# A quantised layer's rounding steps moved between VectorE, ScalarE and GpSimd

## The chip, the cores and the metric

The kernel runs on one core of one Trainium2 chip. The metric is the time of one execution on the device, in microseconds (us). The engines are named as the profile names them: PE is TensorE (matmuls), PEld its weight loads, DVE is VectorE, ACT is ScalarE, POOL is GpSimd, SP is SyncE, which here only issues the transfers.

## The reference, cut to what matters

Four gated layers of attention and feed-forward work on x (8 batches of 128 positions, 128 wide); `x = x + tanh(g) * layer(layernorm(x))` each time. The change lies in the feed-forward of the second layer, which is quantised:

```python
def act_qdq(x):                      # one scale for the whole tensor
    scale = jnp.maximum(jnp.max(jnp.abs(x)) / 32767.0, 1e-12)
    return jnp.clip(jnp.round(x / scale), -32768.0, 32767.0) * scale

x = act_qdq(x)
up = act_qdq(x @ lpbq_dequant(w_up).T)        # w_up, w_gate: 384 x 128
gate = act_qdq(x @ lpbq_dequant(w_gate).T)
sig = fixed_qdq_u16(jax.nn.sigmoid(gate))     # steps of 1/65536
gate = act_qdq(gate * sig)
o = act_qdq(gate * up)
return o @ lpbq_dequant(w_down).T             # w_down: 128 x 384
```

Each `act_qdq` needs the largest magnitude over all 1024 positions and all columns before its first element can be rounded, so the layer has four such barriers in a row.

## The kernel before, in words

Every activation stays in SBUF (on-chip memory). One batch is a tile of 128 partitions by 128 elements. The work is cut into stages; a stage has an item per batch, per expert or just one. The table `PLACE` (lines 87 to 134) gives each item its place in one global order, written out by hand. Each engine has a loop over that order and issues its own part of a stage, strictly in that order; semaphores join the engines. `Chain.do` issues an instruction that raises a semaphore, `Chain.sync` waits for the last one. PSUM results live in eight banks which `Banks` hands out in turn. `WARM` inserts matmuls on the matrix engine whose results nothing reads.

The stages around the change, in their order:

- `f1_t`, `f1_scale`: x normalised and transposed (`zT`); the maximum of x is spread over the partitions by a matmul (`global_max`, line 1407), and VectorE rounds x in two halves of 512 columns: L1673 multiplies by 1/scale and adds the constant MAGIC (12582912.0), L1675 takes it away again, which leaves whole numbers (`xq`). GpSimd fills `vAw` (the tile `late`) in this stage, L716 and L718, for the attention that follows.
- `f1_up`, six items: TensorE computes up and gate, ScalarE copies each bank out (L1139), VectorE takes the maximum of each piece (L1685).
- `f1_gate`: VectorE works out the scales of up and gate (`scale_of`, line 1413, whose last step is L1420). VectorE then makes gate's integers in the four pieces of `CUTS` (512, 1024, 1024 and 512 columns), L1693; ScalarE takes the sigmoid and rounds it, L1262 and L1264; VectorE multiplies and takes the maximum of each piece, L1699 and L1701. GpSimd makes up's integers (`uq`, int16, inside the tile `phase`) in three pieces of 1024, L723.
- `scale_rows`, GpSimd only: some rows are multiplied by the gates (L688), a weight by a gain (L691), and the selector matrices `sel` are filled (L692 to L702), which the last layer needs.
- `ctx_kv`, items 1 to 6: keys and values of the context for later layers; TensorE computes them, ScalarE copies them out (L1139 on `stage_f`). `split2`: ScalarE (L1185) and GpSimd (L665) split the third layer's weights in a high and a low part; four of its items lie between `f1_scale` and the end of `f1_gate`, the last one (item 7) behind the sixth `ctx_kv`. `split_out` (L1191, L672) does the same with other weights of half that size.
- `f1_prod`: scale of gate*sigmoid; ScalarE makes its integers, L1268, in the four pieces; VectorE multiplies them with `uq` (L1713) and takes the maxima (L1715).
- `f1_out`: the last scale; the product `o` is encoded in four groups of two batches, 128x768 each, with MAGIC added and taken away. VectorE does both steps for groups 0 and 2 (L1726, L1728); for 1 and 3 ScalarE does the first (L1273) and VectorE the second (L1728).
- `f1_down`, eight items: TensorE multiplies with w_down (L963), VectorE adds to x (L1733) and takes the norm's statistics; then x's next normalisation (`x2_z`), its transposition (`x2_t`) and the next attention (`a_kv`, `a_stack`) begin, interleaved.

Of the kernel before, what the change touches and what calls it, by code (L numbers as in the profile page):

```python
# [10 lines left out]
ALU = mybir.AluOpType  # L11
ACT = mybir.ActivationFunctionType
# [261 lines left out]
def gated_stack(nc, t):  # L274
    order = schedule()
    with ExitStack() as ctx:
# [147 lines left out]
        magic = sb("magic", [P, 1])  # L424
        primer = sb("primer", [P, 1])
# [165 lines left out]
        def _(pool):  # L591
# [7 lines left out]
            for stage, b in order:  # L599
# [107 lines left out]
                elif stage == "f3_route" and b == 0:  # L707
                    loaded(pool, "l3")
                    pool.wait_ge(sem("tg_ready"), 1)
                    ch.do(pool.tensor_tensor(bs2g[:, :], bs2[:, :], tg[:, 7:8], ALU.mult), sem("bs2g_ready"))  # L710
                    pool.wait_ge(sem("b16_high"), 1)
                    ch.do(pool.tensor_tensor(b16[:, 1, :], b32[:, :], b16[:, 0, :], ALU.subtract), sem("b16_ready"))
                elif stage == "f1_scale":

                    banks.filled(pool, "w1", 0, "u")
                    ch.do(pool.memset(vAw[:, :, :], 0.0))  # L716
                    ch.sync()
                    ch.do(pool.memset(vA[:, :, :, DA:DA + 1], 1.0), sem("vA_ones"))  # L718
                elif stage == "f1_gate":

                    pool.wait_ge(sem("scale_gate"), 1)
                    for k in range(3):
                        ch.do(pool.tensor_scalar(uq[:, k * 1024:(k + 1) * 1024], up[:, k, :], col(q_inv, "up"), None, ALU.mult), sem("up_whole"))  # L723
                elif stage == "x0_back":

                    pool.wait_ge(sem("hv_ready"), b + 1)
                    ch.do(pool.tensor_tensor(hr[:, b, :], hv[:, b, :], mhalf[:, :], ALU.pow), sem("hr_ready"))
# [8 lines left out]
        def _(pe):  # L736
# [19 lines left out]
            for stage, b in order:  # L756
# [202 lines left out]
                elif stage == "f1_down":  # L959
                    pe.wait_ge(sem("o_ready"), b // 2 + 1)  # L960
# [162 lines left out]
        def _(act_):  # L1123
# [17 lines left out]
            for stage, b in order:  # L1141
# [114 lines left out]
                elif stage == "f1_gate":  # L1256
# [3 lines left out]
                    for k, (lo, hi) in enumerate(CUTS):  # L1260
# [3 lines left out]
                        ch.do(A(sig32[:, lo:hi], sgf[:, lo:hi], ACT.Copy, scale=65536.0), sem("sig_rounded"))  # L1264
                elif stage == "f1_prod":
# [3 lines left out]
                elif stage == "f1_out":  # L1269
                    act_.wait_ge(sem("scale_out"), 1)  # L1270
                    for g in (1, 3):
                        o = sg[:, :, g * 2 * P:(g + 1) * 2 * P]
                        ch.do(A(o, o, ACT.Identity, bias=magic[:, :], scale=col(q_inv, "out")), sem("out_rounded"))  # L1273
# [69 lines left out]
        def _(dve):  # L1343
# [83 lines left out]
            for stage, b in order:  # L1427
                if stage == "setup":
# [8 lines left out]
                    ch.do(v.memset(magic[:, :], MAGIC))  # L1437
                    ch.do(v.memset(stats[:, :, :, 6:8], 0.0))
# [277 lines left out]
                elif stage == "f1_out":  # L1716
# [4 lines left out]
                    for g in range(4):  # L1721
                        o = sg[:, :, g * 2 * P:(g + 1) * 2 * P]
                        if g % 2:
                            dve.wait_ge(sem("out_rounded"), g // 2 + 1)
                        else:
                            ch.do(ts(o, o, col(q_inv, "out"), MAGIC, ALU.mult, ALU.add))  # L1726
                            ch.sync()
                        ch.do(ts(o, o, -MAGIC, None, ALU.add), sem("o_ready"))  # L1728
# [105 lines left out]
```

## Time and profile before

| | |
|---|---|
| time of the runs shown | 461.71, 459.0, 460.81 us; median 460.81 |
| the profiled execution | 457.6 us, its span 455.5 us |
| mean granted clock of TensorE | 0.982 of 2.4 GHz |
| busy: PE, DVE, ACT, POOL | 409.0, 380.9, 317.9, 235.6 us |
| instructions | 11768 |

The span is the time from the first to the last instruction of that execution. Busy time is what an engine's own instructions cover. An instruction's record begins when the engine takes it up; where it has to stand still after that, the record is longer, so two instructions of the same form that differ in length are worth a look. Consecutive instructions of one engine overlap a little in the records (some 0.1 us).

### The profile page before, as it was taken

The numbers are of one execution on the slowest core, as the hardware profiler recorded it, in microseconds if no ns is written. First come the engines' busy times: TensorE is split into PE (matmuls) and PEld (weight loads), VectorE is DVE, ScalarE is ACT, GpSimd is POOL, SyncE is SP. The second block draws the span as 40 slices with busy tenths as digits, with TensorE's granted clock in tenths as the row PEclk, the third lists the DMA queues.
The fourth block names the chain that finished last, engine by engine and source line by source line (L and its number), as shares of the span: only waits on it lengthen the run. The fifth ranks groups of instructions, "written<-read, shape, count | busy, mean of one in ns | idle before, by whom it ended". The sixth has DMA issues, their size and how long they took to land.

```text
span 455.5 us, 11768 instructions
## 1 busy us (share of the span) xinstructions
PE 409.0 (90%) x4345; PEld 263.4 (58%) x4345; DVE 380.9 (84%) x1061; ACT 317.9 (70%) x670; POOL 235.6 (52%) x325
## 2 busy tenths in 40 slices
PE   3688998899999969929999999999989999999995
PEld 2655544566666634508566777776656666767442
DVE  7558999978889987988978998999998789898643
ACT  3478869565554457823999999877467579999360
POOL 7336789766676673963365611255675655202000
PEclk9999999999999999977999999999999999999898
DMA  7860000660000000000000000000000000000001
GB/s 230 238 45 20 1 2 1 209 145 2 2 1 0 2 0 1 1 0 1 1 3 3 2 4 3 3 2 2 1 0 2 2 2 1 4 2 3 0 1 47
DMA packets 26004, 11.31 MB, mean 25 GB/s; under 512 B 16358, under 2 KB 22876, under 8 KB 25948
## 3 DMA queue, kind: packets, MB, share of 16 engines
q1 hardware_dynamic: 25948, 10.56, 9.3%
q8 instruction: 36, 0.59, 0.5%
q14 instruction: 20, 0.16, 0.1%
HBM read 10.03 MB, written 0.52 MB: 23 GB/s over the span
## 4 chain that ended last, share of the span: by engine, by line
PE 46%; DVE 35%; issue 6%; ACT 6%; POOL 5%; DMA 1%; DVEq 0%; SPq 0%; ACTq 0%
PE psum L741 13%; PE psum L927 5%; PE psum L914 3%; PE psum L913 3%; PE psum L912 3%; DVE stats L1357 3%; DVE qs L1752 3%; POOL work L678 3%; DVE z L1365 2%; PE psum L1022 2%; DVE work L1638 2%; PE psum L1112 2%; PE psum L1008 2%; DVE at L1650 2%; PE psum L1064 2%
## 5 line engine op out<-in xcount | busy, mean ns | idle before, releaser
L597 POOL TENSOR_TENSOR rstd<-mv,mhalf 128x1 f32<-128x1 f32 x88 | 48.9, 559 | 109.1 <-DVE mv L1359 108.5
L678 POOL TENSOR_TENSOR work<-work 128x512 f16<-128x512 f32 x64 | 74.7, 1190 | 33.4 <-ACT work L1200 33.4
L741 PE MATMUL psum<-maskT,identb 128*128 128x512 bf16 x226 | 65.0, 384 | 1.9 <-DVE t L1560 1.9
L1752 DVE TENSOR_REDUCE qs<-psum 128x4 f16<-128x512 f32 x96 | 59.6, 687 | 3.9 <-PE psum L1022 3.7
L1139 ACT ACTIVATE phase<-psum 128x1024 f16<-128x1024 f16 (+2 forms) x60 | 51.0, 878 | 8.5 <-PE psum L741 6.4
L1250 ACT ACTIVATE work<-psum 128x512 f32<-128x512 f32 x64 | 37.0, 594 | 23.1 <-PE psum L914 21.1
L1200 ACT ACTIVATE work<-work 128x512 f16<-128x512 f32 x64 | 38.7, 627 | 20.3 <-DVE work L1638 14.6
L1316 ACT ACTIVATE phase<-psum 128x512 f32<-128x512 f32 x96 | 50.2, 632 | 0.6 <-PE psum L741 0.2
L927 PE MATMUL psum<-wout,work 128*128 128x128 f16 x768 | 47.9, 219 | 2.6 <-POOL work L678 2.6
L927 PEld LDWEIGHTS psum<-wout,work 128*128 128x128 f16 x768 | 44.6, 98 | 8.4 <-POOL work L678 4.8
L912 PE MATMUL psum<-zTh,split 128*128 128x512 f16 x128 | 48.5, 379 | 0.3 <-POOL zTl L683 0.3
L913 PE MATMUL psum<-zTl,split 128*128 128x512 f16 x128 | 48.5, 379 | 0.0
L914 PE MATMUL psum<-zTh,split 128*128 128x512 f16 x128 | 48.5, 379 | 0.0
L1638 DVE TENSOR_TENSOR work<-work,psum 128x512 f32<-128x512 f32 x64 | 41.5, 678 | 6.6 <-PE psum L914 3.3
L1650 DVE SCALAR_TENSOR_TENSOR at<-psum,gate,at 128x128 f32<-128x128 f32 x112 | 31.2, 340 | 4.5 <-PE psum L927 4.5
L1139 ACT ACTIVATE zT<-psum 128x128 f32<-128x128 f32 x64 | 18.0, 291 | 22.2 <-PE psum L754 21.7
L741 PEld LDWEIGHTS psum<-maskT,identb 128*128 128x128 bf16 x226 | 21.3, 101 | 17.8 <-DVE t L1560 2.9
L659 POOL TENSOR_SCALAR_AFFINE_SELECT phase<-phase 128x512 f32<-128x512 f32 x32 | 19.3, 631 | 14.3 <-ACT phase L1316 14.3
L741 PE MATMUL psum<-phase,late 128*32 128x128 f32 x768 | 26.0, 276 | 0.2
L1365 DVE TENSOR_SCALAR z<-x,mv,rstd 128x128 f32<-128x128 f32 x64 | 24.5, 390 | 1.6 <-POOL rstd L597 1.5
L665 POOL TENSOR_TENSOR split<-stage_f,split 128x512 f16<-128x512 f32 x16 | 20.1, 1258 | 10.9 <-ACT split L1185 10.9
L741 PEld LDWEIGHTS psum<-phase,late 128*32 128x32 f32 x768 | 19.4, 109 | 4.2 <-ACT phase L1316 1.0
(338 smaller groups left out, 950.9 us busy)
## 6 DMA issues: line engine op xcount, KB each, us to landing
stage_f<-in_L_ffn_W_in SPq DMA_DIRECT2D x1, 2048.0 KB, 8.3
stage_f<-in_L_ffn_w SPq DMA_DIRECT2D x1, 2048.0 KB, 8.7
x<-in_x SPq DMA_DIRECT2D x1, 512.0 KB, 4.1
c<-in_ctx SPq DMA_DIRECT2D x1, 512.0 KB, 5.4
w<-in_L_ffn_W SPq DMA_DIRECT2D x2, 256.0 KB
out<-x SPq DMA_DIRECT2D x8, 64.0 KB, 1.6
phase<-in_L_ffn_w_up SPq DMA_DIRECT2D x1, 192.0 KB
phase<-in_L_ffn_w_gate SPq DMA_DIRECT2D x1, 192.0 KB
```

The costliest lines, as they stand in the source:

```text
L597: ch.do(pool.tensor_tensor(rstd[:, col:col + 1], mv[:, col, 1:2], mhalf[:, 0:1], ALU.pow), sem("rstd_ready"))
L678: ch.do(pool.tensor_tensor(hidl[:, n % 2, k, :], act[:, n % 2, k, :], hidh[:, n % 2, k, :], ALU.subtract), sem("hid_low"))
L741: return mm_(out, a, b_, start=True, stop=True)
L912: mm_(u, winh[stage[:2]][:, e, f:f + P], xh, start=True, stop=False)
L913: mm_(u, winh[stage[:2]][:, e, f:f + P], xl, start=False, stop=False)
L914: last = mm_(u, winl[stage[:2]][:, e, f:f + P], xh, start=False, stop=True)
L927: last = mm_(u[:, j * D:(j + 1) * D], h_[:, n % 2, k, j * P:(j + 1) * P], wout16[:, w_, e, k, :], start=(k == 0 and i == 0), stop=(k == 1 ...
L1139: ch.do(A(out, view(u), ACT.Copy), banks.freed(stage, b, name))
L1316: ch.do(A(pT[:, n % 2, j, :, :], u, ACT.Exp, scale=scale), banks.freed(stage, b, f"t{j}"))
L1638: ch.do(tt(act[:, n % 2, k, :], act[:, n % 2, k, :], u, ALU.mult), free_of(stage, b, f"g{k}"))
L1650: ch.do(stt(acc[:, bb, :], ps, s, acc[:, bb, :], ALU.mult, ALU.add), fr)
L1752: ch.do(v.tensor_reduce(groups(qs[:, b, :, 3 * DA:3 * DA + 1], 4)[:, j], u, AX.X, ALU.max, negate=True), free_of(stage, b, f"s{j}"))
```

## The change

Five edits, all around the quantised layer.

1. GpSimd's `vAw` fills wait until both halves of x are rounded.
2. `scale_rows` goes from place 247, behind `f1_gate`, to place 231, right behind `f1_scale`. All places between move up by one, which changes no other order.
3. up's integers are made by ScalarE, in three pieces with the same scale, behind the sigmoids and ahead of `ctx_kv`'s evictions.
4. The second step of the encoding of groups 1 and 3 is done by ScalarE with a new constant column `unmagic` (-MAGIC); VectorE only encodes groups 0 and 2. The matmuls of `f1_down` wait for the semaphore of their group's engine.
5. The scratch area for dynamic transfers is set to 4096 bytes.

```diff
-    "f1_gate": [243], "scale_rows": [247], "f1_prod": [252], "f1_out": [253],
+    "f1_gate": [244], "scale_rows": [231], "f1_prod": [252], "f1_out": [253],
...
+        unmagic = sb("unmagic", [P, 1])
...
                 elif stage == "f1_scale":
                     banks.filled(pool, "w1", 0, "u")
+
+                    pool.wait_ge(sem("xq_ready"), 2)
                     ch.do(pool.memset(vAw[:, :, :], 0.0))
                     ch.sync()
                     ch.do(pool.memset(vA[:, :, :, DA:DA + 1], 1.0), sem("vA_ones"))
-                elif stage == "f1_gate":
-
-                    pool.wait_ge(sem("scale_gate"), 1)
-                    for k in range(3):
-                        ch.do(pool.tensor_scalar(uq[:, k * 1024:(k + 1) * 1024], up[:, k, :], col(q_inv, "up"), None, ALU.mult), sem("up_whole"))
...
                 elif stage == "f1_down":
-                    pe.wait_ge(sem("o_ready"), b // 2 + 1)
+                    pe.wait_ge(sem("o_odd" if b // 2 % 2 else "o_even"), b // 4 + 1)
...
                         ch.do(A(sig32[:, lo:hi], sgf[:, lo:hi], ACT.Copy, scale=65536.0), sem("sig_rounded"))
+
+                    for k in range(3):
+                        ch.do(A(uq[:, k * 1024:(k + 1) * 1024], up[:, k, :], ACT.Copy, scale=col(q_inv, "up")), sem("up_whole"))
...
                     for g in (1, 3):
                         o = sg[:, :, g * 2 * P:(g + 1) * 2 * P]
-                        ch.do(A(o, o, ACT.Identity, bias=magic[:, :], scale=col(q_inv, "out")), sem("out_rounded"))
+                        ch.do(A(o, o, ACT.Identity, bias=magic[:, :], scale=col(q_inv, "out")))
+                        ch.sync()
+                        ch.do(A(o, o, ACT.Identity, bias=unmagic[:, :]), sem("o_odd"))
...
+                    ch.do(v.memset(unmagic[:, :], -MAGIC))
...
-                    for g in range(4):
+                    for g in (0, 2):
                         o = sg[:, :, g * 2 * P:(g + 1) * 2 * P]
-                        if g % 2:
-                            dve.wait_ge(sem("out_rounded"), g // 2 + 1)
-                        else:
-                            ch.do(ts(o, o, col(q_inv, "out"), MAGIC, ALU.mult, ALU.add))
-                            ch.sync()
-                        ch.do(ts(o, o, -MAGIC, None, ALU.add), sem("o_ready"))
+                        ch.do(ts(o, o, col(q_inv, "out"), MAGIC, ALU.mult, ALU.add))
+                        ch.sync()
+                        ch.do(ts(o, o, -MAGIC, None, ALU.add), sem("o_even"))
...
-    nc = _bacc.Bacc("TRN2", target_bir_lowering=False, num_devices=1)
+    nc = _bacc.Bacc("TRN2", target_bir_lowering=False, num_devices=1, dynamic_dma_scratch_size=4096)
```

## Rows read from the trace of the kernel before

**Rows 1.** The page's chain of waits, shares of the span by engine

```profile
PE 46%; DVE 35%; issue 6%; ACT 6%; POOL 5%; DMA 1%; DVEq 0%; SPq 0%; ACTq 0%
```

**Rows 2.** The chain in order of time (start us, us, what)

```profile
167.21 10.62 PE psum L741 x24
```

**Rows 3.** VectorE's timeline (start us, us, what); L1675 by line (min/median/max ns)

```profile
165.04 1.57 DVE L1673 TENSOR_SCALAR c<-zT,q_inv 128x512 f32<-128x512 f32 x1
...
167.08 1.37 DVE L1673 TENSOR_SCALAR c<-zT,q_inv 128x512 f32<-128x512 f32 x1
...
L1675 DVE TENSOR_SCALAR c<-c x2: 428/472/516, 166.6 to 168.5; 128x512 f32<-128x512 f32 x2
```

**Rows 4.** VectorE: L1693 and L1699 by line, two single L1693 in the timeline

```profile
L1693 DVE TENSOR_SCALAR work<-phase,q_inv x4: 488/994/1609, 181.3 to 183.9; 128x512 int16<-128x512 f32 x2, 128x1024 int16<-128x1024 f32 x2
...
183.22 0.74 DVE L1693 TENSOR_SCALAR work<-phase,q_inv 128x1024 int16<-128x1024 f32 x1
...
183.88 1.25 DVE L1693 TENSOR_SCALAR work<-phase,q_inv 128x512 int16<-128x512 f32 x1
...
L1699 DVE SCALAR_TENSOR_TENSOR phase<-split,work x4: 683/1214/1354, 185.3 to 192.1; 128x512 f32<-128x512 int32 x2, 128x1024 f32<-128x1024 int32 x2
```

**Rows 5.** GpSimd's timeline, 165 to 199 us (in brackets: idle before it)

```profile
165.12 1.21 POOL L716 MEMSET late<- 128x1336 f32 x1
...
166.75 1.42 POOL L665 TENSOR_TENSOR split<-stage_f,split 128x512 f16<-128x512 f32 x1
...
179.04 1.16 POOL L665 TENSOR_TENSOR split<-stage_f,split 128x512 f16<-128x512 f32 x1 [4.69 <-ACT split L1185]
...
181.35 9.86 POOL L723 TENSOR_SCALAR phase<-phase,q_inv 128x1024 int16<-128x1024 f32 x3 [1.15 <-DVE q_inv L1420]
...
191.19 2.02 POOL L688 TENSOR_SCALAR rows<-rows,tg 128x128 f32<-128x128 f32 x3
...
194.75 1.09 POOL L695 TENSOR_SCALAR_AFFINE_SELECT sel<-sel 16x1024 f16<-16x1024 f16 x1
...
197.09 1.48 POOL L702 TENSOR_TENSOR sel<-sel 16x512 f16<-16x512 f16 x1
```

**Rows 6.** VectorE timeline at scale_of("prod") and the first two L1713

```profile
195.00 0.85 DVE L1420 TENSOR_TENSOR q_inv<-q_inv,q_unit 128x1 f32<-128x1 f32 x1
196.65 0.91 DVE L1713 TENSOR_TENSOR split<-work,phase 128x512 f32<-128x512 int16 x1 [0.41 <-ACT work L1268]
198.20 1.46 DVE L1713 TENSOR_TENSOR split<-work,phase 128x1024 f32<-128x1024 int16 x1
```

**Rows 7.** ScalarE timeline, 182 to 199 us

```profile
182.56 0.63 ACT L1264 ACTIVATE split<-split 128x512 int32<-128x512 f32 x1
...
183.34 1.15 ACT L1262 ACTIVATE split<-work,q_scale 128x1024 f32<-128x1024 int16 x1
...
188.88 2.53 ACT L1139 ACTIVATE stage_f<-psum 128x512 f32<-128x512 f32 x5
...
192.12 0.62 ACT L1185 ACTIVATE split<-stage_f 128x512 f16<-128x512 f32 x1
...
195.89 3.41 ACT L1268 ACTIVATE work<-phase,q_inv 128x512 int16<-128x512 f32 x4 [3.15 <-DVE q_inv L1420]
```

**Rows 8.** TensorE's timeline; busy PE, PEld, DVE, ACT, POOL and PEclk by windows

```profile
204.86 0.79 PE L741 MATMUL psum<-ident,mx 128*128 128x128 f32 x2 [8.94 <-DVE mx L1718]
...
208.00:218.00 10.00, 9.66 (x62) 8.45 (x63) 9.52 (x32) 4.67 (x17) 5.80 (x12) 0.87 0.01 2
```

**Rows 9.** Timelines of ScalarE, VectorE, TensorE, 206 to 218 us

```profile
206.66 1.95 ACT L1273 ACTIVATE split<-split,magic,q_inv 128x768 f32<-128x768 f32 x2 [7.35 <-DVE q_inv L1420]
...
207.44 1.28 DVE L1728 TENSOR_SCALAR split<-split 128x768 f32<-128x768 f32 x2
...
210.79 0.35 DVE L1733 SCALAR_TENSOR_TENSOR x<-psum,q_last,x 128x128 f32<-128x128 f32 x1
...
217.94 0.38 PE L1008 MATMUL psum<-ident,qs 128*128 128x128 f16 x4 [0.16 <-DVE ks L1382]
```

8 rows, old and new, of the table PLACE are left out of this document.

## The prediction

> **What bounds the kernel now.** I read the chain of waits first. Over the whole span TensorE has 46% of it and VectorE 35% [rows 1], so no one engine sets the time: each stage has to be read by itself. All the edits lie in the quantised layer, 165 to 211 us. There the chain by time gives TensorE one stretch, the 24 matmul passes of `f1_up` from 167.21 [rows 2]. Before that and behind it the chain is VectorE's, rounding, scaling and reducing, with ScalarE and short TensorE steps in between. So I then took VectorE's timeline, and beside it GpSimd's and ScalarE's, and looked for VectorE instructions that take longer than a twin of the same shape. I found eight of them here, each beside a GpSimd instruction.
>
> **What a collision costs.** The two L1673, 128x512, take 1.57 and 1.37 us [rows 3], while the first L1693, also 128x512, takes 0.49 us, ended before GpSimd had got going [rows 4]. The second L1673 ends at 168.45; less 0.49 it did its work from 167.96 on, just ahead of the recorded end (168.17) of the GpSimd subtraction L665 that began at 166.75 [rows 3, 5]. The first likewise worked from 166.12 on, and the memset L716 ends at 166.33. L1420 on one element takes 0.85 and ends at 195.85; the selector L695 ends at 195.84 [rows 5, 6]. So VectorE stands still until about 0.15 to 0.2 us before the GpSimd instruction's recorded end. By this kernel's rows that is a full stop, not a sharing of speed. The Trainium skill says the same (SBUF — State Buffer, section Who interferes with whom): whoever issues first holds the shared port pair and the other fully blocks; the trace agrees with the numbers above. I cite it for its second half: an instruction of VectorE with two SBUF inputs is also blocked, but only by a GpSimd instruction that reads SBUF. That speaks against the moved selectors, since it puts L1420 (two inputs) in danger from the subtractions they push back; I carry it as a rival.
>
> I count every edit in the times of the profiled execution, "gain" being how much earlier than in that trace an event comes.
>
> **Memsets behind the rounding of x.** L1673 then runs free: 165.04 + 0.49, then L1675 at 0.43 (its shorter record; the longer is 0.52) gives 165.99, against 167.16 now. TensorE starts `f1_up` 1.17 us earlier [rows 2, 3]. The second half of x is ready at about 166.85, before TensorE wants it (one 0.88 pair per matmul, 10.62/12, so two pairs after 166.04 is 167.8). What is late next is TensorE itself, whose 10.6 us are unchanged. Queued behind GpSimd's new wait are the memsets, the selectors, two L665 and two half-size ones: their readers (`a_kv`, `ctx_kv`) come over 10 us later. Gain 1.17; 0.9 if a subtraction ahead of the memsets still holds the first L1673 and L1675 keeps its 0.52; 1.25 at the most.
>
> **The selectors ahead of the gate.** L688 to L702 take 191.19 to 198.54, 7.35 us, of which L702 (1.48) spent about 0.5 waiting for VectorE [rows 5]. Memsets from 166.9 take 1.63 (165.12 to 166.75), then the selectors 6.7 to 7.35: 175.2 to 175.9. VectorE only reduces there (L1685, one input each), at TensorE's pace. Then two L665 (1.16 each) and two half-size ones (0.6 each, an estimate from L665): the last L665 of this group starts at 178.7 to 179.4 and lets go 1.0 us later, at 179.7 to 180.4. The gate's L1420 comes at 181.09 - 1.17 = 179.92. Cost 0 to 0.5; I take 0, since the selectors without their wait give the early end. What the edit removes: L1420 at 195.00 loses 0.69, L1713 loses 0.23 (0.91 against the 0.68 of a free L1699 of that size) and 0.25 (1.46 against L1699's 1.21) [rows 4, 6], 1.17 in all if nothing takes its place.
>
> **up's integers from GpSimd to ScalarE.** Three L723 of some 3.3 us each go (9.86) [rows 5]. While they ran, VectorE's L1693 took 0.49, 1.61, 0.74, 1.25 on pieces of 512, 1024, 1024, 512: the twins show 0.87 and 0.76 of waiting. The first L1699 took 1.35, its twin 0.68: 0.67 more [rows 4]. Together 2.3 us of VectorE. Not all of it comes through, as ScalarE's sigmoids feed L1699: their second piece starts at 183.34, when L1693 delivers it, where ScalarE's queue was free at 183.07 (L1264 from 182.56, 0.63, less the 0.1 by which the next one starts inside it) [rows 7], so ScalarE gains 0.27 only, and its second result comes at 185.35, when VectorE would like to read it at 185.1. VectorE's maximum of prod then comes 1.95 earlier (2.3 - 0.3), and scale_prod, with L1420 free, 2.6 earlier.
>
> But ScalarE now has the work. L1268 is the same form, f32 to int16, 3072 elements in four pieces, 3.41 [rows 7]; in three pieces, up to the start of the next instruction, 3.1 (2.9 to 3.4 by the same row). They start at 188.88 - 0.27 = 188.61 and end at 191.7. Behind them in the queue are six evictions of `ctx_kv`, 188.88 to 192.12 now, 3.03 without their 0.2 of waiting, and L1185 (0.5 to the next start): L1268 can start at 195.25 [rows 7]. VectorE has scale_prod at 195.89 - 2.6 = 193.3. So ScalarE is two us late, and L1268 starts only 0.64 earlier than now. This is the step where most of the freed time is lost.
>
> Then VectorE's L1713. The last L665 waits for that L1185 (ends 195.35), so it runs from 195.4 and lets go at about 196.35. L1713 wants to start at 195.25 + 0.76 = 196.0, and has two SBUF inputs: it waits 0.35 and ends at 197.05, against 197.56. Gain 0.5, and the second L1713 adds its 0.25: 0.76 at the end of the stage. With the first edit: 1.93. If that L665 doesn't hold it, 2.28.
>
> **Half of the output's encoding on ScalarE.** Two L1728 (1.28 with the pair beside them, 0.64 each) leave VectorE, which reaches L1733 at 209.65 instead of 210.79 [rows 9]; ScalarE gets two passes of 1.0. Its results are ready at 208.75 and 210.75, as seen from `f1_out`'s present place; TensorE wants the last pair of batches after 214. But TensorE bounds here: from 208 to 218 it is busy 9.66 of 10 us, at a mean clock of 0.87 [rows 8], and its first matmul still waits for VectorE's first two passes. So of 1.1 us on VectorE only the gap ahead of `a_stack` comes through: the 0.16 us in which TensorE waited for L1382 [rows 9]. Cover gone: if TensorE were at full clock from the start, up to 1.1. Bounds 0 to 1.1, I take 0.16, near the busy row.
>
> The constant `unmagic`, a memset of one column, lies in the setup before x has landed: 0. The smaller DMA scratch serves no instruction of the trace; only addresses move: 0, and I see no row that gives it either sign.
>
> **Sum.** 1.17 + 0.76 + 0.16 = 2.1 us. Behind 218 every engine's work is only shifted, no load is awaited, so it stays. The profiled execution took 457.6 us (span 455.5), 3.2 below the median of the runs shown, 460.81; I take the sum off both: 455.5 and 458.7.
>
> **Rivals.**
> A. TensorE's clock comes back sooner. TensorE idles 8.94 us before the last global maximum [rows 8]; the mean of 0.87 over 208 to 218 is 2.6 us at 1.2 GHz and the rest at 2.4, so the clock rises at 210.6, 5.7 us after the work began. A start two us earlier may find the rise at a different distance. The 2.4 us of `f1_down` at half clock cost 1.2; with half of that saved, and VectorE now ahead by 1.1 to use it: 2.1 + 0.7 = 2.8, so 458.0. For: the work began 5.7 us ahead of the rise, and some of it would fit in less. Against: nothing ties the rise to this change.
> B. New collisions and ScalarE later still. L1420 of the gate behind the pushed L665 (0.5), ScalarE's passes at 1.13 each (+0.3), the first edit at 0.9: 2.1 - 1.1 = 1.0, so 459.8. For: the estimated ends of GpSimd's queue straddle 179.92. Against: each is a small miss of its own.
> C. The gain is made and used up later, where TensorE is full: 0, so 460.8. For: TensorE is busy 97% from 208 to 218. Against: it starts earlier as well, and nothing fixed in time stands behind it.
> D. Slower: the clock stays low. The idle stretch grows to about 10 us. Each us of TensorE at 1.2 GHz costs 0.5. If the rise comes more than 4.2 us later, as seen from the start of work, than the present 5.7, the gain is gone; at 7 us, to the end of `a_kv`, it costs 3.5 and the result is 462.2. For: the stretch is the longest idle one of this part. Against: TensorE is as busy after it as now. The Trainium skill (TensorE: Matmul & The Clock Gate, What's actually happening) calls the window of observation free-running, so the rise may fall differently from execution to execution; one trace can't show that.
> E. ScalarE isn't late, because up's three passes and the evictions are done by 193.3: 1.17 + 2.6 + 0.5 = 4.3, so 456.5. Against: that asks for two us less than [rows 7] add up to.
>
> **Chances.** Forecast 0.50, A 0.14, B 0.15, C 0.10, D 0.07, E 0.04. Its own range is 458.0 to 459.5. The range given reaches up to 461.3, over B and C, and leaves out D's bad half; it reaches down to 456.4, over A and E, which are one spread. A measurement of this kernel tells some 0.5% (2.3 us) from no change, so the lines are at 458.5 and 463.1: the forecast lies just inside "same" and spreads over the line, giving 0.2 of its 0.50 to faster. Faster 0.2 + 0.14 + 0.04 = 0.38; slower, the worst half of D and what I can't see, 0.06; same 0.56.
>
> **What would show it.** L1673 twice at about 0.5 and `f1_up` 1.1 to 1.2 us earlier; L1693 at 0.49, 0.74, 0.74, 0.49; L1268 starting right behind L1185 with no idle time and the chain running through ScalarE in 188 to 196; L1713's first at about 1.0; TensorE without a gap from `f1_down` on although VectorE waits for PSUM. The prediction is wrong if L1268 still waits for VectorE, if `f1_down` starts less than 1.4 or more than 2.6 us earlier, or if what it gains isn't in the span.

## The result and the profile after

| | before | after |
|---|---|---|
| median of 20 runs | 460.59 us | 457.57 us |
| lowest to highest | 457.77 to 463.4 | 454.07 to 461.58 |
| ratio | | 0.9929, 95% interval 0.9909 to 0.9949 |
| profiled execution: span | 455.5 us | 458.3 us |
| busy DVE / ACT / POOL | 380.9 / 317.9 / 235.6 us | 374.3 / 322.6 / 223.8 us |

The change gained 3.0 us by the medians, 2.3 to 4.2 by the interval; 2.1 had been forecast. The profiled execution of the changed kernel was a long one: its first rounding pass of x began at 170.68 instead of 165.04, with all the difference ahead of the layer. So no time since the start of one trace is compared with one of another here. All positions are counted from the start of the first rounding pass of x (L1673 before, L1677 after) in the same trace.

This origin has one flaw. In the first trace of the changed kernel, and in e8's, TensorE was granted 1.2 GHz just ahead of it, and the time from the maximum of x (`mx`, L1663 before, L1667 after) to the first rounding pass took 1.78 and 1.77 us instead of 1.47. In these two traces every position reads 0.3 us too early against the others.

VectorE's timeline of the changed kernel (start us, us, what):

```profile
170.68 0.49 DVE L1677 TENSOR_SCALAR c<-zT,q_inv 128x512 f32<-128x512 f32 x1
...
172.64 1.20 DVE L1428 TENSOR_SCALAR q_step<-q_unit 128x2 f32<-128x2 f32 x1
...
186.06 2.21 DVE L1697 TENSOR_SCALAR work<-phase,q_inv 128x512 int16<-128x512 f32 x4
...
188.43 0.68 DVE L1703 SCALAR_TENSOR_TENSOR phase<-split,work 128x512 f32<-128x512 int32 x1
190.13 1.23 DVE L1703 SCALAR_TENSOR_TENSOR phase<-split,work 128x1024 f32<-128x1024 int32 x1 [0.29 <-ACT split L1262]
...
196.35 0.16 DVE L1708 TENSOR_REDUCE mx<-part 128x1 f32<-128x4 f32 x1
...
200.69 1.13 DVE L1717 TENSOR_TENSOR split<-work,phase 128x512 f32<-128x512 int16 x1 [1.89 <-ACT work L1269]
...
208.68 0.16 DVE L1722 TENSOR_REDUCE mx<-part 128x1 f32<-128x4 f32 x1
...
213.69 0.35 DVE L1734 SCALAR_TENSOR_TENSOR x<-psum,q_last,x 128x128 f32<-128x128 f32 x1
```

The gate passes and the same two maxima (of prod, and the last one) in VectorE's timeline of the kernel before:

```profile
181.29 3.84 DVE L1693 TENSOR_SCALAR work<-phase,q_inv 128x512 int16<-128x512 f32 x4
...
193.49 0.16 DVE L1704 TENSOR_REDUCE mx<-part 128x1 f32<-128x4 f32 x1
...
204.65 0.16 DVE L1718 TENSOR_REDUCE mx<-part 128x1 f32<-128x4 f32 x1
```

The rounding pass of 1.57 us [rows 3] takes 0.49. The four gate passes take 2.21 us; they took 3.84. The first L1703 takes 0.68 instead of 1.35 [rows 4], and the second now waits for a sigmoid (0.29). Then the new thing: VectorE waits 1.89 us for ScalarE before the first product. ScalarE's timeline of the same execution says why:

```profile
193.41 3.21 ACT L1265 ACTIVATE phase<-phase,q_inv 128x1024 int16<-128x1024 f32 x3
196.53 3.01 ACT L1137 ACTIVATE stage_f<-psum 128x512 f32<-128x512 f32 x6
199.39 0.66 ACT L1183 ACTIVATE split<-stage_f 128x512 f16<-128x512 f32 x1
199.91 3.43 ACT L1269 ACTIVATE work<-phase,q_inv 128x512 int16<-128x512 f32 x4
```

No gap: up's three passes, the six copies of `ctx_kv`, the weight copy, and only then prod's integers, which waited 3.15 us for VectorE before [rows 7]. The chain of waits in order of time, same trace, runs through just these:

```profile
187.97 1.05 ACT split L1260
...
194.45 2.17 ACT phase L1265 x2
196.62 2.91 ACT stage_f L1137 x6
199.53 0.52 ACT split L1183
200.05 0.62 ACT work L1269
200.69 1.15 DVE split L1717
```

TensorE's timeline of the same execution:

```profile
170.35 1.91 PE L739 MATMUL psum<-maskT,identb 128*128 128x512 bf16 x4
172.06 10.53 PE L739 MATMUL psum<-c,w8T 128*128 128x512 f32 x24
...
208.89 0.80 PE L739 MATMUL psum<-ident,mx 128*128 128x128 f32 x2 [9.71 <-DVE mx L1722]
...
212.22 4.04 PE L961 MATMUL psum<-w8T,split 128*128 128x128 f32 x30 [0.19 <-DVE split L1729]
...
220.84 0.38 PE L1006 MATMUL psum<-ident,qs 128*128 128x128 f16 x4
```

And the first `f1_down` matmuls of the kernel before, whose first `a_stack` is the last of [rows 9]:

```profile
208.19 4.72 PE L963 MATMUL psum<-w8T,split 128*128 128x128 f32 x30 [0.19 <-DVE split L1728]
```

`f1_up` begins 1.38 after the first rounding pass instead of 2.17. VectorE had delivered at 171.63; TensorE was still in four matmuls that nothing reads, at 1.2 GHz. `f1_down` begins at 41.54 (before: 43.15) and the first `a_stack` at 50.16 (before: 52.90). So the layer gained 2.74 us, of which 1.13 behind the start of `f1_down`. Counted from the maximum of x, `a_stack` comes at 51.95 instead of 54.37, a gain of 2.4. What follows `a_stack` is as long as before (237.4 and 237.5 us).

### The profile page after: what moved, and what is told of

It is laid out like the page before. It is cut to its first block, busy times and chain, and to the rows that moved or that the text cites. A ratio compares the mean times of both kernels' runs of the same rounds, so it can differ in the third digit from the quotient of the medians.

```text
span 458.3 us, 11770 instructions
## 1 busy us (share of the span) xinstructions
PE 410.3 (90%) x4345; PEld 264.0 (58%) x4345; DVE 374.3 (82%) x1060; ACT 322.6 (70%) x675; POOL 223.8 (49%) x322
## 4 chain that ended last, share of the span: by engine, by line
PE 49%; DVE 27%; ACT 11%; issue 6%; POOL 3%; DMA 2%; SPq 1%; DVEq 0%; ACTq 0%
PE psum L739 15%; PE psum L925 6%; PE psum L911 3%; PE psum L910 3%; PE psum L912 3%; DVE qs L1753 3%; POOL work L679 3%; DVE stats L1360 2%; PE psum L1020 2%; DVE z L1368 2%; PE psum L1006 2%; PE psum L1110 2%; DVE at L1654 2%; PE psum L1062 2%; DVE work L1642 2%
## 5 line engine op out<-in xcount | busy, mean ns | idle before, releaser
L666 POOL TENSOR_TENSOR split<-stage_f,split 128x512 f16<-128x512 f32 x16 | 18.9, 1180 | 18.6 <-ACT split L1183 18.6
```

## The experiments

Each kernel's own trace was read at the same points. Positions in us from the start of the first rounding pass; "stretch" is from the first `f1_down` matmul to the first `a_stack`; "low" is the time in the first 8 us of it that TensorE was granted 1.2 GHz (16 us times one minus the mean clock).

| kernel | f1_up | gate passes | max of prod | prod's integers | last max | f1_down | a_stack | stretch, low | ratio of runs (95%) |
|---|---|---|---|---|---|---|---|---|---|
| before | 2.17 | 16.25 | 28.45 | 30.85 | 39.61 | 43.15 | 52.90 | 9.75, 2.4 | 1 |
| after | 1.38 | 15.38 | 25.67 | 29.23 | 38.00 | 41.54 | 50.16 | 8.62, 1.0 | 0.9929 (0.9909-0.9949) |
| e0 after again | 1.00 | 15.25 | 25.54 | 29.10 | 37.86 | 41.41 | 50.09 | 8.68, 1.1 | 0.9949 (0.9929-0.9969) |
| e1 up on GpSimd | 1.00 | 15.27 | 27.48 | 29.18 | 37.48 | 41.02 | 49.66 | 8.64, 1.0 | 0.9916 (0.989-0.9942) |
| e2 encoding on VectorE | 1.00 | 15.27 | 25.55 | 29.12 | 37.88 | 41.42 | 51.18 | 9.76, 0.8 | 0.9928 (0.9903-0.9953) |
| e3 fills early | 2.18 | 16.22 | 26.51 | 30.08 | 38.85 | 42.39 | 50.97 | 8.58, 0.1 | 0.9917 (0.9889-0.9945) |
| e4 selectors late | 1.01 | 15.05 | 26.65 | 28.89 | 37.65 | 41.20 | 49.76 | 8.56, 0.8 | 0.9914 (0.9885-0.9942) |
| e5 encoding alone | 2.18 | 16.25 | 28.46 | 30.87 | 39.62 | 43.16 | 52.38 | 9.22, 2.2 | 0.9981 (0.9965-0.9998) |
| e6 up alone | 2.18 | 16.25 | 27.86 | 30.10 | 38.86 | 42.41 | 52.16 | 9.75, 0 | 0.995 (0.9928-0.9971) |
| e7 prod first | 1.00 | 15.25 | 25.54 | 27.43 | 35.73 | 39.27 | 48.58 | 9.31, 2.4 | 0.9882 (0.9856-0.9909) |
| e8 constant alone | 1.86 | 15.94 | 28.14 | 30.54 | 39.29 | 42.84 | 52.59 | 9.75, 0 | 0.9984 (0.9972-0.9997) |
| e9 clock kept | 1.00 | 15.24 | 25.53 | 29.09 | 37.86 | 41.10 | 51.63 | 10.53, 5.0 | 0.9919 (0.989-0.9947) |
| e10 both | 1.00 | 15.25 | 25.53 | 27.44 | 35.74 | 38.98 | 47.54 | 8.56, 0 | 0.9832 (0.9804-0.986) |
| e12 fills and encoding | 1.00 | 15.04 | 27.24 | 29.64 | 38.39 | 41.94 | 51.45 | 9.51, 2.9 | 0.9946 (0.9918-0.9975) |

The runs can't tell the six rows below "before" from each other. The positions repeat to 0.02 us where neither the kernels nor TensorE's clock ahead of them differ, but each row is one trace. So the verdicts rest on positions, and on the runs only for e7 and e10.

One more thing sets the runs apart: where TensorE's clock falls. Among runs with the same mean clock, 0.978 or 0.979, the median is 460.17 us for the kernel before (31 runs taken beside the experiments) and 457.56 for the changed one (9 of the 20 above): 2.6 us, close to what the layer gained.

### e0: the changed kernel again

No edit.

> The changed kernel once more, unaltered, for its own runs beside those of the experiments. In the trace used so far f1_up started 1.38 us after the first rounding pass, with TensorE at 1.2 GHz just before; in four relatives it started after 1.00 us with TensorE at 2.4 GHz. Theory: at 2.4 GHz it is 1.00 here as well, the layer up to the first a_stack takes 49.8 us (50.16 less 0.38, 52.90 in the kernel before). Rival (the 1.38 belongs to the kernel): 1.38 and 50.2.

1.00 and 50.09. So the theory's first half holds: 1.17 us is what the fills' wait gives, and the 1.38 was TensorE's slow clock in that one execution. The second half, 49.8, missed: of the 0.38 us only 0.13 are left at the gate passes and 0.07 at `a_stack`. One new collision took 0.20 of it, and it shows in VectorE's timeline of this run, where the gate's scale is worked out:

```profile
182.56 0.43 DVE L1419 TENSOR_SCALAR q_scale<-gmax,q_step 128x2 f32<-128x2 f32 x1
```

GpSimd's timeline of the same run, its last weight subtraction:

```profile
181.81 1.14 POOL L666 TENSOR_TENSOR split<-stage_f,split 128x512 f16<-128x512 f32 x1
```

The two elements take 0.43 instead of 0.23.

### e1, e4 and e12: up and the selectors, one, the other or neither

e1 gives up's passes back to GpSimd:

```diff
-                    for k in range(3):
-                        ch.do(A(uq[:, k * 1024:(k + 1) * 1024], up[:, k, :], ACT.Copy, scale=col(q_inv, "up")), sem("up_whole"))
+                elif stage == "f1_gate":
+                    pool.wait_ge(sem("scale_gate"), 1)
+                    for k in range(3):
+                        ch.do(pool.tensor_scalar(uq[:, k * 1024:(k + 1) * 1024], up[:, k, :], col(q_inv, "up"), None, ALU.mult), sem("up_whole"))
```

e4 puts the selectors back to their old place; e12 does both.

```diff
-    "f1_gate": [244], "scale_rows": [231],
+    "f1_gate": [243], "scale_rows": [247],
```

> The changed kernel with one edit undone: up's integers are made by GpSimd again. All times run from the start of the first rounding pass of x in the same trace. Theory (GpSimd's passes hold VectorE up, ScalarE's passes then hold up the prod stage): the four gate passes take 3.8 us again instead of 2.2, the maximum of prod comes at about 27.9 instead of 25.67, ScalarE starts prod's integers as soon as the scale is there, at some 29.6 (it waits for VectorE, not the reverse), against 29.23; so this edit alone is worth little, 0 to 0.5 us at the end of the stage and in the whole. Rival (ScalarE has room, the edit is what makes the kernel faster): without it prod's integers start 1.5 us or more later than 29.23 and the whole is 2 us slower than the changed kernel.

> The changed kernel with the selectors behind the gate again. GpSimd has nothing else in the gate stage now, so they run right after their place comes, at once behind the last weight subtraction, that is beside the gate's scale and its four passes. Theory: two or three of VectorE's gate passes or scale steps then take 0.3 to 0.9 us longer, together 1 to 2 us; as ScalarE is late by 1.5 us at prod, only the part that delays the first gate piece comes through: the whole loses 0.3 to 1.0 us. Rival (ScalarE's lateness hides all of it): within 0.2 us of the changed kernel.

> The changed kernel with both the up edit and the selector edit undone: the wait of the fills and the encoding are left. Theory (the selectors, behind GpSimd's up passes, again hold the prod scale and the first two products by 0.69, 0.23 and 0.25 us, but the 0.2 us by which a pushed weight subtraction held the gate's scale goes): f1_up at 1.00, the gate passes at 15.05 and 3.84 long, prod's integers at 29.7, the last maximum at 38.4, a_stack at 50.6, against 50.09 with all edits and 49.66 with only the up edit undone. Rival (the selector edit is worth nothing here either): a_stack at 49.7.

The position of the last maximum, which the clock behind it doesn't touch, makes a table of its own:

| last maximum | selectors late | selectors early |
|---|---|---|
| up on GpSimd | 38.39 (e12) | 37.48 (e1) |
| up on ScalarE | 37.65 (e4) | 37.86 (e0) |

Either edit alone pays, 0.91 and 0.74 us; both together 0.53. With the selectors early, moving up to ScalarE costs 0.38 us, where the expectation had it worth 0 to 0.5: its part of the gain on VectorE (maximum of prod at 25.54 instead of 27.48) is used up by ScalarE's queue, so that prod's integers start only 0.08 earlier than in e1, and the weight subtraction behind that queue then holds the first product for 0.44. e1's expectation had 29.6 for prod's integers; they came at 29.18, waiting for VectorE as it said. ScalarE's timeline of e1:

```profile
191.00 3.12 ACT L1142 ACTIVATE stage_f<-psum 128x512 f32<-128x512 f32 x6
194.01 0.62 ACT L1188 ACTIVATE split<-stage_f 128x512 f16<-128x512 f32 x1
197.31 3.41 ACT L1272 ACTIVATE work<-phase,q_inv 128x512 int16<-128x512 f32 x4 [2.68 <-DVE q_inv L1426]
```

And VectorE's:

```profile
183.40 3.84 DVE L1700 TENSOR_SCALAR work<-phase,q_inv 128x512 int16<-128x512 f32 x4
...
198.07 0.69 DVE L1720 TENSOR_TENSOR split<-work,phase 128x512 f32<-128x512 int16 x1 [0.40 <-ACT work L1272]
```

The gate passes are held again (3.84), but ScalarE has 2.68 us to spare, and the first product runs free (0.69 instead of 1.13), as the weight subtraction has long been done. e4's expected loss didn't come: VectorE was held as foreseen (two L1703 of 1.67 and 2.09 instead of 1.22), ScalarE's lateness hid that, and the 0.20 of the gate's scale came back: 0.2 us faster at the last maximum, 0.3 at `a_stack`. In e12, selectors late and up on GpSimd, the old collisions are back to the hundredth (0.85, 0.91, 1.46, as in [rows 6]) and its last maximum, 38.39, was expected at 38.4; its `a_stack` came 0.85 later than expected, for the reason of the next part.

### e2, e5 and e9: what paces f1_down

e2 undoes the encoding edit in the changed kernel. e5 has it alone in the kernel before, with `o_odd` and `o_even` as in the change:

```diff
-                        ch.do(A(o, o, ACT.Identity, bias=magic[:, :], scale=col(q_inv, "out")), sem("out_rounded"))
+                        ch.do(A(o, o, ACT.Identity, bias=magic[:, :], scale=col(q_inv, "out")))
+                        ch.sync()
+                        ch.do(A(o, o, ACT.Identity, bias=unmagic[:, :]), sem("o_odd"))
...
-                    for g in range(4):
+                    for g in (0, 2):
```

e9 leaves the encoding as the change has it and only works on TensorE's clock: 44 instead of 8 unread matmuls behind prod's maximum.

```diff
-    ("f1_out", 0): 8
+    ("f1_out", 0): 44
```

> The changed kernel with one edit undone: VectorE does the second step of all four groups of the output again. Theory A (VectorE paces the eight items of f1_down at 1.04 us each, a busy TensorE only follows): from the first f1_down matmul to the first a_stack takes 9.75 us as in the kernel before instead of 8.6, whatever TensorE's clock does, and the whole is 1.1 us slower. Theory B (TensorE bounds there and the 1.1 us came from its clock rising earlier in that one execution): with the clock low for about 1.6 us of f1_down the stretch stays at 8.6 to 8.8, and the whole loses 0.2 us.

> The kernel before with the encoding edit alone (and the constant and the scratch size that go with it). Theory (VectorE paces f1_down when TensorE's clock is up early, TensorE when it stays low): everything up to the last maximum is as in the kernel before (39.61 us after the first rounding pass); from the first f1_down matmul to a_stack 8.6 to 8.7 us where the clock is back within 1.7 us of the first f1_down matmul, up to 9.3 where it takes 3 us or more, against 9.75; whole 0.5 to 1.1 us faster. Rival (my recorded step: TensorE bounds whatever its clock): 9.6, whole 0.2 us faster.

> The changed kernel with 44 instead of 8 matmuls that nothing reads behind the global maximum of prod, so that TensorE idles 2 us instead of 9.7 ahead of the last maximum. Theory A (VectorE paces f1_down): the last maximum's two matmuls take 0.4 to 0.5 instead of 0.8 us and VectorE reads it 0.3 us sooner; from the first f1_down matmul to a_stack stays at 8.6 us. Whole 0.2 to 0.4 us faster. Theory B (TensorE's clock bounds there): that stretch falls to about 8.0 us as well, whole 0.9 us faster.

e2 lost 1.09 us by its stretch, 9.76 against 8.68, as theory A says. TensorE's timeline of e2 has a gap in it:

```profile
209.68 3.96 PE L961 MATMUL psum<-w8T,split 128*128 128x128 f32 x30 [0.19 <-DVE split L1730]
214.29 0.33 PE L752 MATMUL psum<-ident,z 128*128 128x128 f32 x1 [0.65 <-DVE z L1366]
```

The maximum was read 0.3 us sooner in e9, as expected. But its `f1_down` went as neither theory had it. Its 44 matmuls ended 2.15 us ahead of the last maximum's two. The clock fell 1.2 us after these two had begun, at 205.6, which is 1.8 us ahead of the first `f1_down` matmul, and stayed at 1.2 GHz for the first 5.0 us of `f1_down`. Busy times by windows of e9 (first column, after the length, PE; the third number from the end is TensorE's clock):

```profile
200.00:204.40 4.40, 2.28 (x11) 0.83 (x9) 4.26 (x6) 0.00 (x0) 0.00 (x0) 1.00 0.00 0
...
205.60:207.40 1.80, 0.83 (x3) 0.11 (x1) 1.70 (x5) 1.46 (x2) 0.00 (x0) 0.51 0.00 0
207.40:212.40 5.00, 4.95 (x23) 4.96 (x24) 3.95 (x12) 2.85 (x4) 1.53 (x3) 0.50 0.01 3
```

Its stretch was the longest of all, 10.53. Put in order, the stretch against the time at 1.2 GHz puts all traces in one order, one execution each:

| | low: 0 | 0.1 | 0.8 | 1.0 | 1.1 | 2.2 | 2.4 | 2.9 | 5.0 |
|---|---|---|---|---|---|---|---|---|---|
| second pass shared (new encoding) | 8.56 | 8.58 | 8.56 | 8.62, 8.64 | 8.68 | 9.22 | 9.31 | 9.51 | 10.53 |
| second pass on VectorE (old) | 9.75, 9.75 | | 9.76 | | | | 9.75 | | |

With the old encoding VectorE paces the stretch, 9.75 whatever the clock up to 2.4 us of 1.2 GHz. With the new one VectorE needs 8.6, and from about 1 us of low clock on TensorE paces it, at half a microsecond more for each one (8.1 + 0.5 x low fits the seven traces from 1.0 on to 0.07). So both theories were half right: the edit is worth 1.1 us where the clock is back early and 9.75 - 9.31 = 0.44 at 2.4 us of low clock, as in the trace of the kernel before. e5 alone shows that: 0.5 us in its positions, 0.0 to 0.4% in the runs (0.9981).

Busy times by windows, first 8 us of `f1_down`, columns as in [rows 8]. The changed kernel:

```profile
212.22:220.22 8.00, 8.00 (x55) 7.07 (x56) 7.47 (x26) 5.41 (x15) 5.12 (x11) 0.94 0.00 1
```

And e5, the encoding alone:

```profile
209.68:217.68 8.00, 8.00 (x52) 7.32 (x53) 7.15 (x26) 4.78 (x12) 4.68 (x10) 0.86 0.01 3
```

TensorE is "busy" 8.00 of 8 us in both, though by the table the first is near VectorE's 8.6 and the second is paced by TensorE.

### e3: the fills

```diff
-                    pool.wait_ge(sem("xq_ready"), 2)
```

> The changed kernel without the wait in front of GpSimd's two fills. Theory: the first rounding pass of x takes 1.57 us again (the fill starts just ahead of it), the second one meets what stands behind the fills, now a selector pass or row scaling, and f1_up starts 2.2 us after the first rounding pass began instead of 1.38; the whole loses 0.8 to 1.2 us. Rival (the two passes were slow for another reason): both stay at 0.5 us and nothing is lost.

`f1_up` at 2.18 against 1.00, the first rounding pass at 1.58 us again, the second at 0.58; `a_stack` 0.88 later. Of the 1.18, 0.2 isn't seen behind the gate, as the pushed subtraction misses the gate's scale then. VectorE's timeline of e3 at the first pass:

```profile
168.06 1.58 DVE L1675 TENSOR_SCALAR c<-zT,q_inv 128x512 f32<-128x512 f32 x1
```

GpSimd's, the fill beside it:

```profile
168.16 1.21 POOL L717 MEMSET late<- 128x1336 f32 x1
```

### e6 and e8: up alone, the constant alone

e6 is the kernel before with up's passes on ScalarE, ahead of its six copies:

```diff
-                elif stage == "f1_gate":
-                    pool.wait_ge(sem("scale_gate"), 1)
-                    for k in range(3):
-                        ch.do(pool.tensor_scalar(uq[:, k * 1024:(k + 1) * 1024], up[:, k, :], col(q_inv, "up"), None, ALU.mult), sem("up_whole"))
+                    for k in range(3):
+                        ch.do(A(uq[:, k * 1024:(k + 1) * 1024], up[:, k, :], ACT.Copy, scale=col(q_inv, "up")), sem("up_whole"))
```

e8 is the kernel before with the new constant, which nothing reads here, and the scratch size:

```diff
+        unmagic = sb("unmagic", [P, 1])
...
+                    ch.do(v.memset(unmagic[:, :], -MAGIC))
...
-    nc = _bacc.Bacc("TRN2", target_bir_lowering=False, num_devices=1)
+    nc = _bacc.Bacc("TRN2", target_bir_lowering=False, num_devices=1, dynamic_dma_scratch_size=4096)
```

> The kernel before with the up edit alone: ScalarE makes up's integers, nothing else changes, so GpSimd's selectors follow the last weight subtraction and run beside the gate. Theory (what VectorE gains ScalarE's queue takes back): the maximum of prod comes 1 to 2 us earlier than 28.45, prod's integers start at 30.2 to 30.5 against 30.85, the last maximum at 38.9 to 39.1 against 39.61; whole 0.5 to 0.7 us faster. Rival (the up edit carries most of the change's gain): prod's integers start 1.5 us or more earlier and the whole gains 1.5 us.

> The kernel before with the unused constant column and the smaller scratch area alone, which only move addresses. Theory: each interval of the layer is as before (52.90 us up to a_stack, or 52.9 less 0.0 to 0.1 by the clock), whole within 0.2%. Rival (addresses or the start-up matter; the change's runs gained 3.0 us where its layer gained 2.4 to 2.8): 0.3 us or more faster, in the part ahead of the layer.

e6's end is the theory's: prod's integers at 30.10, the last maximum 0.75 us earlier. Its maximum of prod came only 0.59 earlier and not 1 to 2, since the selectors now ran beside the gate (the pieces of 1024 took 1.67 and 2.09 there, as in e4). Its runs gained more than the layer, 0.5% (0.3 to 0.7%).

e8's positions gain 0.31, all in `f1_up` (1.86), but that is the flaw of the origin: the rounding pass began 0.31 us later by TensorE's slow clock, and the fill, which didn't wait for it, now began 0.23 ahead of it instead of 0.08 behind. Counted from the maximum of x, `a_stack` comes at 54.36 in e8 and 54.37 in the kernel before: the constant and the scratch size gained nothing in the layer.

Its runs lie at 0.9984, 0.03 to 0.28% faster, and their mean clocks say in what way. Ten of e8's 12 runs have a mean clock of 0.982 or more, with a median of 458.77 us; of the 32 runs of the kernel before beside it 6 have such a clock, with a median of 458.76. At the same clock there is no gain. The same holds in part for e6: 8 of its 9 runs have 0.982 or more. Why the clock fell less often in these runs stays open, and so does how much of the change's 3.0 us, beyond the layer's 2.4 to 2.8, comes from it.

### e7 and e10: ScalarE's order

In ScalarE's queue alone, the six copies and the weight copy go behind prod's integers, into the 7.35 us in which ScalarE waits for the last scale [rows 9]. No other engine's order changes.

```diff
-            for stage, b in order:
+            mine = list(order)
+            late_ = [("ctx_kv", i) for i in range(1, 7)] + [("split2", 7)]
+            mine = [o for o in mine if o not in late_]
+            at_prod = mine.index(("f1_prod", 0)) + 1
+            mine[at_prod:at_prod] = late_
+            for stage, b in mine:
```

e10 has this and 40 unread matmuls at the place of e9's 44.

> The changed kernel, but in ScalarE's queue alone the last six copies of ctx_kv and the weight copy behind them come after prod's integers instead of before; GpSimd's last weight subtraction moves back with them. Theory (ScalarE's queue holds up prod): prod's integers start when their scale is there, 27.65 us after the first rounding pass began against 29.23, and the first product is no longer held by the weight subtraction (0.68 instead of 1.13 us); the last maximum comes at 36.1 instead of 38.0, unless the subtraction, now later, holds another product by up to 0.9 us. Whole: 1.0 to 1.9 us faster than the changed kernel. Rival (TensorE needs the banks sooner, so the copies are waited for): f1_out's maximum or f1_down starts late and nothing is gained.

> Both of the two before in one kernel, with 40 such matmuls. Theory: their gains add, 1.3 to 2.3 us below the changed kernel, as they lie one behind the other in the chain. Rival (the extra matmuls, in front of the last maximum in TensorE's queue, now end after that maximum is ready): f1_out is late by up to 1 us and half of the gain goes.

ScalarE's timeline of e7:

```profile
195.10 3.41 ACT L1274 ACTIVATE work<-phase,q_inv 128x512 int16<-128x512 f32 x4 [1.63 <-DVE q_inv L1428]
198.42 3.00 ACT L1137 ACTIVATE stage_f<-psum 128x512 f32<-128x512 f32 x6
201.29 0.66 ACT L1188 ACTIVATE split<-stage_f 128x512 f16<-128x512 f32 x1
205.41 1.03 ACT L1279 ACTIVATE split<-split,magic,q_inv 128x768 f32<-128x768 f32 x1 [3.46 <-DVE q_inv L1428]
```

VectorE's:

```profile
195.86 0.69 DVE L1722 TENSOR_TENSOR split<-work,phase 128x512 f32<-128x512 int16 x1 [0.41 <-ACT work L1274]
```

ScalarE waits for VectorE again (1.63), the product runs free (0.69 instead of 1.13), the last maximum comes 2.13 us earlier than in e0. e7's stretch was one of those with a slow clock (9.31), so 1.5 of it showed at `a_stack`. In e10 the clock fell nowhere in this layer. Its busy times by windows, columns as in [rows 8]:

```profile
194.00:203.00 9.00, 9.00 (x43) 4.03 (x41) 7.85 (x14) 6.84 (x11) 0.67 (x1) 1.00 0.00 0
203.00:206.90 3.90, 1.71 (x9) 1.10 (x8) 3.11 (x9) 1.45 (x2) 0.96 (x1) 1.00 0.00 0
206.90:212.00 5.10, 5.05 (x41) 4.80 (x42) 4.75 (x17) 3.66 (x7) 2.35 (x5) 1.00 0.01 3
```

The first row is the filling, TensorE busy 9.00 of 9 us. From the last maximum to `f1_down` it then takes 0.30 us less (38.98 - 35.74 against 3.54 in e7), and the stretch is 8.56. e10 ran at 452.97 us against 460.45, ratio 0.9832, interval 0.9804 to 0.986: 1.7% faster than the kernel before and 1% faster than the changed one, more than e10's expectation. Its layer explains 2.55 us of that (47.54 against 50.09 in e0). Another 1.9 lie behind `a_stack`, 235.6 us against 237.5, where the two kernels don't differ: the clock didn't fall there, as the last part shows. Whether the filling has a part in that isn't shown: six traces without any such filling (e2, e3, e6, e7, e8, e12) have the short end too.

## Why the prediction was right, and where it wasn't

- **Fills behind the rounding.** Forecast 1.17 us; 1.17 in every trace with the clock up (2.17 to 1.00), 0.79 in the first trace (0.5 if counted from the maximum of x). The cover was named (TensorE wants the second half later), the four slow unread matmuls were not.
- **Selectors.** Cost forecast 0 of a range to 0.5; measured 0 in the first trace, 0.20 in e0, at L1419, the first step of the gate's scale, and not at its last (L1420 before, L1423 after) as rival B had it. What they had taken from prod's stage (1.17 forecast in three collisions) is confirmed by e12, where all three return.
- **up's integers.** VectorE's maximum of prod 1.95 us earlier beyond the first edit; measured 1.91. ScalarE late by two us, prod's integers earlier by only 0.64; measured 0.75. First product held by GpSimd's last subtraction, 1.03 us long; measured 1.13. At the end of the stage 0.76; measured 0.74 (1.61 less the 0.87 at the gate). The ends of this chain held to 0.1 us, one link didn't. The scale of prod came 2.2 us earlier and not 2.6, since TensorE began the maximum's two matmuls 0.55 us after it was ready (197.06 against 196.51), behind matmuls of `ctx_kv` and unread ones. So ScalarE was 1.5 us late and not two; as it was late either way, the sum didn't notice. What the prediction had not drawn is the comparison of e1: beside the selectors' edit this one costs 0.38 us.
- **Encoding.** This is the term that failed: 0.16 us, with "TensorE bounds here". In the first trace the stretch got 1.13 shorter. The step took TensorE's 97% busy time [rows 8] for a bound. But at that trace's clock TensorE alone needs 9.3 (e7), and the stretch took 9.75: VectorE set it. The upper bound (1.1, "if TensorE were at full clock") was the answer for the executions whose clock is up early, and 0.44 for the one profiled before.
- **Rival A** (clock back sooner) was seen in the first trace: 1.0 us of 1.2 GHz in the stretch instead of 2.4. Of the 1.13 us, 0.44 needs no earlier clock (9.75 - 9.31) and 0.69 is the clock's (9.31 - 8.62), which is A's price of 0.7. That the total, 2.74, lies so near its 2.8 is luck, as the slow clock ahead of `f1_up` and the missed 0.44 enter it too. Nothing ties the early clock to the change: e7, with the change in it, had 2.4, and e6, without its fills, 0.
- **Rivals B to E.** B's collision came at a smaller price; C's and D's losses didn't show: behind `a_stack` nothing was given back. E is disproved as it stood (ScalarE was late), and e7 is what it takes to make it true.
- **Whole time.** 458.7 us forecast, 457.57 measured, from 2.1 against 3.0 us of gain. The forecast lies just below the interval of these runs (2.3 to 4.2) and inside that of e0, the same kernel again (1.4 to 3.3). The layer's own gain, from the maximum of x, is 2.4 us in the first trace and 2.8 in e0, with the clock's share in it, and explains most of the 3.0. That the sum came near has its luck: the encoding was 0.3 to 0.9 short, the gate's collision 0.2 the other way.

How VectorE's instructions with two SBUF inputs are held shows in the traces too. A product takes 1.14 us in e4 beside GpSimd's subtraction, which reads SBUF, and 0.69 in e7 without it. And in e4 an L1703, also with two inputs, takes its free 0.68 beside a fill, which reads nothing, while a fill held the one-input rounding pass (1.58 in e3). VectorE's timeline of e4:

```profile
185.65 0.68 DVE L1703 SCALAR_TENSOR_TENSOR phase<-split,work 128x512 f32<-128x512 int32 x1
```

GpSimd's:

```profile
185.57 0.94 POOL L693 MEMSET sel<- 16x1024 f16 x1
```

The two-input rule of the Trainium skill (SBUF — State Buffer, Who interferes with whom) agrees with both.

## What to carry to other kernels

An instruction longer than its twin, beside another engine's one, gives the price of a collision to 0.1 us; but the fix is worth only what the next queue lets through, so follow the moved work through the whole in-order queue it joins, and look there for an idle stretch to push other work into. Two fixes of the same stage are to be measured one by one and together: each paid here, and the second took back part of the first. A busy share near 100% doesn't show which engine paces a stretch; the waits of the engines beside it, or the same stretch at another clock, do. And an origin for positions has to be checked too: where the clock differs just ahead of it, it moves by itself.

## What the runs showed of the hardware

- VectorE got in between the halves of one GpSimd instruction. The first L723 of the kernel before is recorded from 181.35 to 184.85; L1693's second piece, 0.74 us long when free, ends at 183.30:

```profile
181.35 3.50 POOL L723 TENSOR_SCALAR phase<-phase,q_inv 128x1024 int16<-128x1024 f32 x1 [1.15 <-DVE q_inv L1420]
```

```profile
181.69 1.61 DVE L1693 TENSOR_SCALAR work<-phase,q_inv 128x1024 int16<-128x1024 f32 x1
```

  GpSimd's timeline first, then VectorE's, both of the kernel before. VectorE's piece must have run from 182.56 on, in the middle of L723. So the prediction's full stop to the end of GpSimd's instruction doesn't hold for this form. The Trainium skill (SBUF — State Buffer, Who interferes with whom) has the pair held for the whole instruction; for this form the measurement differs, for the shorter ones it agrees.
- A `tensor_scalar` of two elements is held like a long one: L1428 took 1.20 beside the fill and L1419 0.43 beside a subtraction, against 0.17 and 0.23.
- TensorE's clock differs from execution to execution of one order of work: 0, 2.2 and 2.4 us at 1.2 GHz in `f1_down` in e8, e5 and the kernel before, whose TensorE work up to there is the same. The Trainium skill (TensorE: Matmul & The Clock Gate, What's actually happening) calls the observation free-running; the traces agree.
- A second such place is near the end. In six of the 14 traces (before, after, e0, e1, e4, e5) TensorE is granted 1.2 GHz for 3.4 us at about 430 us, and in exactly these the part behind `a_stack` takes 237.4 to 237.5 us; in the other eight it takes 235.5 to 235.9. A third is at about 88 us: nine traces have 3.4 us at 1.2 GHz there, and their layer begins at 167.7 to 170.7 us; in the other five (before, e5, e6, e9, e12) it begins at 165.0 to 166.7. The kernels' orders of work don't differ at either place. Windows at the second place, of e0, then of e10:

```profile
427.70:431.70 4.00, 4.00 (x8) 1.58 (x8) 3.03 (x8) 0.17 (x1) 0.55 (x1) 0.67 0.00 0
```

```profile
427.10:431.10 4.00, 4.00 (x16) 1.99 (x14) 0.65 (x3) 1.09 (x3) 0.55 (x1) 1.00 0.00 0
```
